# B for both ways of a bidirectional scan in one TensorE product, with the way-back diagonals built from an SBUF copy

## The edit

For every forward segment TensorE multiplies by the weights of both ways at once (32 columns instead of 16), and makes no B for segments of the way back. ScalarE copies the way-back half out of PSUM into a new SBUF tile `btb`, which holds four token blocks. A diagonal of the way forward is built from PSUM as before, one of the way back from `btb`. The copies stand at step 11 of the segments that prepare a forward segment, and two ahead of the loop; there, the first diagonal moves from step 11 to step 12.

```diff
@@ -169,6 +169,7 @@
         dut = sb("dut", [128, 2, TB, DI])
         bd = sb("bd", [128, TB, N, PG])
         xe = sb("xe", [DI, HC])
+        btb = sb("btb", [128, CQ, TB, N])
         cst = sb("cst", [K * N, HC])
         carry = sb("carry", [DI, N])
 
@@ -233,8 +234,8 @@
 
         x_ready, x_min, x_exp, x_ln, x_delta, x_du = (sem(n) for n in (
             "dt_ready", "dt_clamped", "dt_exp", "dt_ln", "delta", "du"))
-        dut_ready, dut_copied, bt_ready, d_built = (sem(n) for n in (
-            "du_t", "du_t_copied", "b_t", "b_diag"))
+        dut_ready, dut_copied, bt_ready, bt_copied, d_built = (sem(n) for n in (
+            "du_t", "du_t_copied", "b_t", "b_t_copied", "b_diag"))
         c_ready, c_copied, carried = sem("c_rows"), sem("c_rows_copied"), sem("carried")
         c_stored = [sem(f"c_stored{q}") for q in range(Q)]
         c_loaded = [sem(f"c_spread{r}") for r in range(NCR)]
@@ -506,6 +507,15 @@
                     opt_ge(act, carried, carries(t - 1, i // 2), (t - 1) % CQ != 0)
                 act.wait_ge(b_ready, 4 * (4 * t + i) + g + 1)
                 act.activation(b_room(t, i, g), b_bank(g), ACT.Copy).then_inc(b_copied, 1)
+
+
+            def copy_bt(s):
+
+                q = segment(s)[2]
+                act.wait_ge(bt_ready, q + 1)
+                opt_ge(act, d_built, TB * K * CQ, q >= CQ)
+                act.activation(btb[:, q % CQ], ps[:, SB_, 0:TB * K * N].rearrange("p (i k n) -> p i k n", i=TB, k=K)[
+                    :, :, 1, :], ACT.Copy).then_inc(bt_copied, 1)
 
 
             def carry_on(s, h):
@@ -567,6 +577,7 @@
                         act.wait_ge(q_w, q + 1)
                         act.activation(fa[:, q, :], ps[:, early_var[q], :], ACT.Relu, bias=chn("bi")).then_inc(q_f0, 1)
 
+            copy_bt(0)
             softplus(0)
             copy_c(0)
             copy_dut(0)
@@ -579,6 +590,7 @@
             for g in (0, 2):
                 copy_b(0, 1, g)
             copy_c(1)
+            copy_bt(1)
 
             for s in range(NSEG):
                 for n in range(N):
@@ -599,6 +611,8 @@
                             copy_b(t, i, g)
                     if n == (10 if s == 0 else 9) and s + 2 < NSEG and segment(s + 2)[1] == 0:
                         copy_c(s + 2)
+                    if n == 11 and s + 2 < NSEG and segment(s + 2)[1] == 0:
+                        copy_bt(s + 2)
                     if n == 12 and s + 2 < NSEG:
                         copy_dut(s + 2)
                     if s == NSEG - 1:
@@ -875,9 +889,11 @@
 
             def diagonal(s, i):
 
-                dve.wait_ge(bt_ready, s + 1)
+                _, k, q = segment(s)
+                dve.wait_ge(bt_copied, q + 1 if k == 0 else (q // CQ + 1) * CQ)
                 opt_ge(dve, b_ready, 4 * (4 * (s - 1) + 3 + i // 2), s > 0)
-                dve.tensor_tensor(bd[:, i], ps[:, SB_, i * N:(i + 1) * N].unsqueeze(2).to_broadcast([128, N, PG]),
+                bt = ps[:, SB_, i * K * N:i * K * N + N] if k == 0 else btb[:, q % CQ, i, :]
+                dve.tensor_tensor(bd[:, i], bt.unsqueeze(2).to_broadcast([128, N, PG]),
                                   con("id32").unsqueeze(1).to_broadcast([128, N, PG]), ALU.mult).then_inc(d_built, 1)
 
             def copy_b0(i, g):
@@ -947,7 +963,7 @@
                         clamped(s + 2)
                     if n == (8 if s == 0 else 7) and s + 2 < NSEG:
                         delta(s + 2)
-                    if n == (12 if s == 0 else 11) and s + 2 < NSEG:
+                    if n == (12 if s == 0 or s + 2 < NSEG and segment(s + 2)[1] == 0 else 11) and s + 2 < NSEG:
                         diagonal(s + 2, 0)
                     if n > 13 and s + 2 < NSEG:
                         diagonal(s + 2, n - 13)
@@ -1108,15 +1124,16 @@
             def b_t(s):
 
                 _, k, q = segment(s)
+                if k == 1:
+                    return
                 if s == 0:
                     pe.wait_ge(xz_done, 2 * Q)
-                elif k == 0:
+                else:
                     pe.wait_ge(c_copied, rows_copied(s))
-                else:
-                    pe.wait_ge(x_delta, s + 1)
                 for i in range(TB):
-                    m = pe.matmul(ps[:, SB_, i * N:(i + 1) * N], u[:, q * HC + i * 128:q * HC + (i + 1) * 128],
-                                  xb[:, k, :], start=True, stop=True)
+                    m = pe.matmul(ps[:, SB_, i * K * N:(i + 1) * K * N],
+                                  u[:, q * HC + i * 128:q * HC + (i + 1) * 128],
+                                  xb[:].rearrange("p k n -> p (k n)"), start=True, stop=True)
                 m.then_inc(bt_ready, 1)
 
 
```

## What the kernel has to compute

```python
xs = jnp.stack([xx, jnp.flip(xx, axis=-1)], axis=1)          # way 0 forward, way 1 back
x_dbl = jnp.einsum('bkdl,kcd->bkcl', xs, x_proj_w)
dts, Bs, Cs = jnp.split(x_dbl, [R_, R_ + N_], axis=2)        # Bs: 16 rows per way
...
def step(h, inp):
    dt, ut, bt, ct = inp
    h = jnp.exp(dt[..., None] * A) * h + (dt * ut)[..., None] * bt[:, :, None, :]
    y = jnp.einsum('bkdn,bkn->bkd', h, ct)
    return (h, y)
```

## Baseline

| what | value |
| --- | --- |
| median of 3 runs | 526.68 us |
| profiled execution, its own time / span | 528.33 us / 526.7 us |
| TensorE matmul busy | 469.7 us (89%) |
| VectorE busy | 432.3 us (82%) |
| ScalarE busy | 390.1 us (74%) |
| GpSimd busy | 353.2 us (67%) |
| mean TensorE clock granted | 0.987 |
| L904 scans, 256 | 1269 ns each with a carry, 1213 ns without |
| L428 products on GpSimd, 128 | 2363 ns each |
| L904 idle before, ended by L525 (decays) | 9.3 us and 6.8 us |
| L880 diagonals, 64 | 669 ns each |
| L1118 B with tokens on partitions, 128 instructions | 16.6 us |

### Its profile

How to read it: one execution, slowest core, us unless ns; L and a number is a source line. 1 busy time by engine, 2 the same in 40 slices (tenths; PEclk the granted TensorE clock), 3 DMA queues, 4 the chain that set the end, 5 groups by cost and what they waited for, 6 DMA issues and landing times.

```text
span 526.7 us, 7159 instructions
## 1 busy us (share of the span) xinstructions
PE 469.7 (89%) x2354; PEld 237.0 (45%) x2354; DVE 432.3 (82%) x493; ACT 390.1 (74%) x711; POOL 353.2 (67%) x180
## 2 busy tenths in 40 slices
PE   3558879999989899999999998999999889999996
PEld 2334344444445445444444354444445333456555
DVE  6897668989999999989999999999999999422321
ACT  2036578888897989889897879898897987555651
POOL 4433057787878888887888878888878987331230
PEclk9999959999999999999999999999999999999999
DMA  8404603354544464454555465745544542043451
GB/s 273 134 0 169 240 21 151 159 174 174 210 174 161 161 239 159 171 179 189 201 192 180 186 206 178 250 170 189 199 172 168 217 176 80 0 123 94 146 151 49
DMA packets 24146, 85.08 MB, mean 162 GB/s; under 512 B 3630, under 2 KB 13999, under 8 KB 15663
## 3 DMA queue, kind: packets, MB, share of 16 engines
q1 hardware_dynamic: 22082, 81.24, 43.1%
q0 software_dynamic: 1152, 3.15, 2.3%
q10 hardware_dynamic: 876, 0.24, 0.2%
HBM read 80.82 MB, written 3.80 MB: 161 GB/s over the span
## 4 chain that ended last, share of the span: by engine, by line
PE 35%; ACT 28%; DVE 23%; issue 8%; DMA 2%; POOL 2%; ACTq 1%; POOLq 1%; DVEq 0%
DVE big L904 13%; PE ps L1158 12%; ACT big L508 11%; ACT ps L525 10%; PE ps L1137 5%; PE ps L1230 5%; DVE bd L880 4%; PE ps L1118 3%; ACT dut L498 2%; PE ps L1090 2%; PE ps L1104 2%; ACT xe L485 2%; DMA ch<-chan 1%; ACT xe L483 1%; POOL big L428 1%
## 5 line engine op out<-in xcount | busy, mean ns | idle before, releaser
L428 POOL TENSOR_TENSOR big<-big 128x1024 f32<-128x1024 f32 x128 | 300.8, 2363 | 57.4 <-DVE big L904 55.1
L904 DVE TENSOR_TENSOR_SCAN big<-ps,carry,big 128x512 f32<-128x512 f32 x192 | 236.9, 1269 | 10.3 <-ACT ps L525 9.3
L1158 PE MATMUL ps<-big,cf 128*128 128x512 f32 x512 | 240.7, 603 | 1.2 <-POOL big L428 1.2
L525 ACT ACTIVATE ps<-dl,na 128x512 f32<-128x512 f32 x256 | 176.7, 697 | 24.4 <-DVE big L904 23.4
L508 ACT ACTIVATE big<-ps 128x512 f32<-128x512 f32 x252 | 135.3, 592 | 21.5 <-PE ps L1137 21.5
L1158 PEld LDWEIGHTS ps<-big,cf 128*128 128x128 f32 x512 | 91.7, 190 | 109.9 <-issue 100.2
L1137 PE MATMUL ps<-bd,dut 32*128 32x256 f32 x1024 | 77.1, 417 | 23.7 <-ACT big L508 21.9
L1137 PEld LDWEIGHTS ps<-bd,dut 32*128 32x128 f32 x1024 | 48.3, 192 | 75.4 <-ACT big L508 45.7
L904 DVE TENSOR_TENSOR_SCAN big<-ps,big 128x512 f32<-128x512 f32 x64 | 75.9, 1213 | 7.1 <-ACT ps L525 6.8
L880 DVE TENSOR_TENSOR bd<-ps,cf 128x512 f32<-128x512 f32 x64 | 42.7, 669 | 4.6 <-PE ps L1137 2.6
L316 POOL DMA_DIRECT2D wes<-wsum x24 | 13.1, 546 | 45.1 <-issue 43.7
(11 more groups left out here) (172 smaller groups left out, 360.5 us busy)
## 6 DMA issues: line engine op xcount, KB each, us to landing
big<-crow SPq DMA_DIRECT2D x64, 1024.0 KB, 4.7
wes<-wsum SPq DMA_DIRECT2D x40, 128.0 KB, 3.0
wes<-wsum POOLq DMA_DIRECT2D x24, 128.0 KB, 2.8
big<-tokrow SPq DMA_DIRECT2D x2, 1024.0 KB, 6.3
big<-wr SPq DMA_DIRECT2D x1, 2048.0 KB, 11.4
wsum<-big SPq DMA_DIRECT2D x1, 2048.0 KB, 7.6
h_t<-z SPq DMA_DIRECT2D x8, 128.0 KB, 2.8
crow<-cst SPq DMA_DIRECT2D x8, 64.0 KB, 4.6
```

The costliest lines, as they stand in the source:

```text
L428: pool.tensor_tensor(pv[:, at % NPV], hb[:, s % 2, 2 * j:2 * j + 2, :], cr[:, blk % NCR, n:n + 2, :], ALU.mult).then_inc(p_done, 1)
L525: act.activation(ps[:, AB + st % NA, :], dl[:, s % 3, :], ACT.Exp, scale=na[:, k * N + n:k * N + n + 1]).then_inc(a_ready, 1)
L904: dve.tensor_tensor_scan(h, way(ps[:, AB + st % NA, :]), h, initial, ALU.mult, ALU.add).then_inc(scan_done, 1)
L1158: pe.matmul(ps[:, YB, :], con("cen128"), pv[:, at % NPV, w, :], start=False, stop=stop).then_inc(sum_done, 1)
```

## Timing with the edit

Slower: a run takes 5.1% more time than it did.

The changed kernel takes 552.75 us (median of 4 runs, 549.8 to 556.92) against 526.57 us before (4 runs, 526.26 to 528.3). The ratio is 1.0511, 95% interval 1.0473 to 1.0549: 26.2 us slower. The forecast had the right sign, with 539 us a little under half the size (12.4 us), and the time lies above its range of 529 to 548 us.

The account below looks back on a forecast made before the run. No engine had much room: ScalarE, VectorE and TensorE took turns ending last in the scan loop. From 526.7 us, 10 to 18 us of waiting after slack, less 2 to 3 us gained, made about 539 us, 80% range 529 to 548.

Parts of the forecast that it names:

- the right sign: Whole kernel: predicted slower, chance 0.82; within 0.5% 0.08; faster by over 0.5% 0.10.
- two SBUF inputs collide with GpSimd: Way-back diagonals on VectorE: reading B and identity from SBUF, they contend exclusively with GpSimd products; rival without collisions: 524.5 us.
- 2 to 3 us of waiting in four diagonals: Scan loop, each of eight segments: VectorE diagonals wait for running GpSimd products, about 1 us left behind an even scan.
- one behind an odd scan: Scan loop: a way-back diagonal following an odd scan may start before the GpSimd product and so not wait.
- The slack of 0.7 us per segment: VectorE's waiting for decays, 16.1 us or 1.0 per segment, absorbs some 0.7 us of each segment's diagonal waiting.
- The gain from TensorE, 2 to 3 us: Eight segments preparing a way-back segment: TensorE no longer makes B (0.96 us), giving back 0.2 to 0.4 us each.

## Review

### Why the prediction had the sign and missed the size

**The main cause.** A diagonal of the way back reads both inputs, B and the identity, from SBUF after the change. When GpSimd is in a product that reads SBUF, such an instruction on VectorE finishes only 0.55 us after the product's end. 24 of 32 diagonals met one and took 1.64 to 2.04 us instead of 0.67 us, 27.2 us of waiting together. With these diagonals put back to PSUM and all else of the change kept, the kernel took 524.09 us instead of 552.75; with them put into SBUF in the kernel before, and nothing else changed, 554.4 us.

**That two SBUF inputs collide with GpSimd: right.** It was read from one VectorE operation of 1.29 us that ended 0.55 us after a GpSimd product, and from that product's 2.69 us, where 2.36 are usual. The longer product belongs to another meeting, with a VectorE operation that had begun 0.25 us ahead of it (start, length, instruction, kernel before):

```profile
433.88 0.73 DVE L913 SCALAR_TENSOR_TENSOR big<-u,ch,big 128x512 f32<-128x512 f32 x1
```

So each of the two meetings held up one side, the one that began later. The same 0.55 us stood behind 24 diagonals, and with most of GpSimd's products cut to 64 of 512 tokens the diagonals took 0.666 us. The Trainium skill ("SBUF — State Buffer", section "SBUF: two separate sides") says that whichever of the two starts first has the shared interface for its whole instruction and the other is blocked. The traces agree on who is held up: with the second diagonal moved to a place where it mostly started 0.25 us ahead of the product, it took 0.66 us and the product 2.62 instead of 2.35 us.

**Which diagonals wait: three of four, and the waiting was sized too low.** The forecast had 2 to 3 us of waiting in four diagonals. Measured were 1.07 to 1.20, 1.30 to 1.37, 0 and 0.97 to 1.03 us, 3.4 us a group on average. The third, behind the odd scan 15, got in first, as was thought possible for one behind an odd scan. The first is behind an odd scan too and counted fully, since GpSimd was still catching up on products there. Against the middle of the forecast, 2.5 us, that is 7.2 us in eight segments.

**The slack of 0.7 us per segment: a step that failed outright.** It was taken from VectorE's 16.1 us of waiting for decays, as 1.0 us for each of 16 segments. The eight segments in question held only 4.8 us of it, 0.51 us each and 0.88 us in two. And it was subtracted from the cost beside the gain from TensorE, while the two are the same time: in the kernel that took 524.09 us, where TensorE makes no B for the way back, those waits fall to 0.28 and 0.46 us. Counted once, nothing was left. The scan loop, first scan to last, took 383.19 us with the diagonals put back to PSUM and 410.52 us in the changed kernel, which is 27.3 us more for 27.2 us of waiting: every wait went through in full. In the kernel before, with only these diagonals put into SBUF, a segment grew by 3.04 us for 3.34 us of waiting (3.00 for 3.60 in the segments with more slack). So the slack there was 0.3 us, 0.6 in two segments, and not 0.7 (one of the eight is left out, where TensorE was late and part of its lateness fell under the wait for GpSimd); removing TensorE's products shortens the same segments by 0.34 and 0.55 us. Taken off for nothing, the 0.7 us make 5.6 us in eight segments.

**The gain from TensorE, 2 to 3 us: right alone, and nothing beside the waits.** With the diagonals in PSUM it is 3.3 us of loop and 2.3 us of the median, where the interval of the runs just includes no change. With the diagonals in SBUF the loop takes 410.52 us without TensorE's products for the way back and 410.59 us with them.

**The sum.** Forecast: 10 to 18 us less 2 to 3, about 12. Measured in the loop of the profiled execution: 27.3 less 3.3, 24.0 us. The missing 12 us are the 7.2 us of waiting and the 5.6 us of slack, less 0.8 us by which the gain was larger than 2.5. The span grew by only 21.4 us there, as the part ahead of the first scan was 2.3 us shorter (63.0 against 65.3 us). The median of the runs grew by 26.2 us: the profiled execution was the slowest of four before (528.3 us) and the fastest of four after (549.8 us). What spreads them from 549.8 to 556.92 us no trace here shows.

**What it was not.** The wider product, the eight copies (196 ns at the median) and the moved first diagonal are all in the kernel that took 524.09 us. TensorE's granted clock fell in the changed kernel to a mean of 0.962, from 0.987. One more stretch of 13.7 us at 1.2 GHz lies ahead of the loop, which began 2.3 us earlier all the same, and four stretches of 3.4 us lie in the loop. Two of its segments of the same work, one with such a stretch and one without, last equally long (columns: window, length, busy us and instructions of PE, PEld, DVE, ACT and POOL, then the granted clock, the DMA share and GB/s):

```profile
144.56:170.99 26.43, 23.55 (x108) 10.23 (x108) 26.10 (x23) 20.43 (x38) 20.70 (x10) 0.94 0.44 159
196.87:223.30 26.43, 21.94 (x108) 9.70 (x108) 26.10 (x23) 20.55 (x39) 20.71 (x10) 1.00 0.43 160
```

TensorE was busy 1.6 us longer in the first, and VectorE, which sets the pace with 26.10 of 26.43 us, not at all. So the lower clock cost nothing there. Each of the four stretches began 0.3 to 1.4 us after TensorE had waited 2.0 us for a late diagonal, while three more such waits had none behind them. That the waits bring the lower clock on is likely, and not shown.

### What to carry to other kernels

Before an operand of a VectorE instruction moves from PSUM to SBUF, look at its other operand and at GpSimd: with both in SBUF, each meeting with a long GpSimd product that reads SBUF cost here nearly what was left of the product (1.07 us with 1.19 us left). If it has to be so, put it where VectorE starts ahead of GpSimd; one diagonal in four moved by one scan took the kernel from 552.75 to 543.07 us. And when an estimate has a gain and a slack on the same engine, ask whether both are the same idle time, because it can be spent only once.

### What was not expected of the hardware

The end of the waiting instruction follows GpSimd's end with hardly any spread: 0.55 to 0.56 us for all 24 diagonals. One alone takes 0.67 us, so about 0.1 us of it is over before the wait, by estimate from these two numbers. It fits that, with the second diagonal moved, two began in the last 0.05 us of a product and took 0.66 us all the same. The blocked GpSimd product shows less: 2.62 instead of 2.35 us, 0.27 us of the 0.41 us for which its record overlaps with the diagonal's. And the two sides are unequal behind the same scan: VectorE, which comes to the diagonal in its own order, began 0.24 to 0.25 us ahead of GpSimd, which waits for the scan to be reported done, and had the interface all eight times.
